# Two conv buffers, early weights, shared norm tiles and moved weight casts in a two-layer kernel on eight cores

**Profile.** One profiled execution on the slowest core, in us unless ns is written; L12 is line 12 of the kernel. 1 busy time (PEld: TensorE's weight loads), 2 busy tenths in 40 slices (PEclk: granted clock), 3 DMA queues, 4 the chain that ended last, 5 costly groups with the idle time before them and its releaser, 6 DMA issues.

```text
span 3253.8 us, 40908 instructions; the slowest of 8 cores (3226.8 to 3253.8 us)
## 1 busy us (share of the span) xinstructions
PE 2198.2 (68%) x12592; PEld 1101.9 (34%) x12592; DVE 2422.0 (74%) x2189; ACT 1686.2 (52%) x2478; POOL 1257.1 (39%) x682
## 2 busy tenths in 40 slices
PE   5777776978899996434665665566665565766656
PEld 2333333433344443212333333233333233333323
DVE  6877776623232425369999988999989999999958
ACT  2576765322122122534665795555965569756533
POOL 1111100101000001015665777566676667787810
PEclk9999998989899998666877788778787878877878
DMA  6442422599333995620000022000130001110062
GB/s 147 43 46 25 45 23 42 85 187 154 104 115 91 194 169 123 216 76 4 14 14 14 32 52 48 13 14 10 59 75 14 14 12 59 40 26 4 4 193 85
DMA packets 184723, 218.39 MB, mean 67 GB/s; under 512 B 112608, under 2 KB 114848, under 8 KB 182400
## 3 DMA queue, kind: packets, MB, share of 16 engines
q0 software_dynamic: 121904, 84.54, 19.6%
q1 hardware_dynamic: 62608, 131.24, 12.7%
HBM read 246.55 MB, written 55.57 MB: 93 GB/s over the span
## 4 chain that ended last, share of the span: by engine, by line
DVE 32%; PE 29%; issue 17%; ACT 9%; DMA 7%; POOL 4%; DVEq 1%; SPq 1%; ACTq 0%; POOLq 0%
DVE H L1800 12%; DVE XC L1767 4%; POOL HC L1379 4%; PE PS L1009 4%; PE PS L1024 3%; PE PS L994 3%; PE PS L1041 3%; DMA SW3H<-wfsc 3%; PE PS L997 3%; PE PS L1487 3%; DMA x_spill<-XL 3%; ACT DA L1690 2%; ACT DIAG L1666 2%; PE PS L536 2%; PE PS L1558 2%
## 5 line engine op out<-in xcount | busy, mean ns | idle before, releaser
L1379 POOL TENSOR_TENSOR HC<-H,CREP 128x1024 bf16<-128x1024 bf16 x512 | 1110.2, 2188 | 551.8 <-DVE H L1800 349.4
L1558 PE MATMUL PS<-DIAG,UT 128*128 128x128 bf16 x4096 | 389.0, 251 | 475.0 <-DVE H L1800 470.6
L1690 ACT ACTIVATE DA<-DT,ACOL 128x1024 bf16<-128x1024 bf16 x512 | 578.0, 1144 | 192.8 <-DVE H L1800 192.1
L1800 DVE TENSOR_TENSOR_SCAN H<-DA,CARRY,PS 128x1024 bf16<-128x1024 bf16 x256 | 581.6, 2326 | 41.9 <-POOL HC L1379 18.6
L1800 DVE TENSOR_TENSOR_SCAN H<-DA,ZEROB,PS 128x1024 bf16<-128x1024 bf16 x256 | 583.7, 2327 | 29.4 <-POOL HC L1379 9.5
L1558 PEld LDWEIGHTS PS<-DIAG,UT 128*128 128x128 bf16 x4096 | 317.4, 114 | 719.8 <-issue 700.1
L1568 PE MATMUL PS<-HC,EYEB 128*128 128x512 bf16 x1024 | 379.1, 459 | 110.5 <-DVE XS L1811 66.3
L1487 PE MATMUL PS<-HLN,WIN 128*128 128x512 bf16 x1024 | 306.6, 441 | 62.8 <-ACT SPR L1676 23.4
L1087 DVE SCALAR_TENSOR_TENSOR XTM<-PS,XTM 128x1024 f32<-128x1024 f32 x48 | 58.7, 1222 | 236.7 <-PE PS L1041 138.6
L536 PE MATMUL PS<-ZLN,WHD 128*128 128x512 bf16 x768 | 191.6, 397 | 3.9 <-ACT HH L636 2.7
L1060 ACT ACTIVATE H1B<-PS,FB 128x512 f32<-128x512 f32 x64 | 44.0, 688 | 289.8 <-PE PS L997 289.7
(11 more groups left out here) (232 smaller groups left out, 3634.9 us busy)
## 6 DMA issues: line engine op xcount, KB each, us to landing
W1E<-L_ffn_w POOLq DMA_DIRECT2D x8, 2048.0 KB, 25.4
SW1H<-wfsc SPq DMA_DIRECT2D x64, 256.0 KB, 5.4
SW3H<-wfsc SPq DMA_DIRECT2D x64, 256.0 KB, 5.5
W2E<-L_ffn_w POOLq DMA_DIRECT2D x8, 2048.0 KB, 30.3
WIN<-wmsc SPq DMA_DIRECT2D x64, 256.0 KB, 2.6
CREP<-bc_rows SPq DMA_DIRECT2D x16, 1024.0 KB, 4.7
XTM<-x_in SPq DMA_DIRECT2D x8, 1024.0 KB, 14.6
wfsc<-L_ffn_sw POOLq DMA_DIRECT2D x32, 256.0 KB, 10.8
```

Source lines behind the costliest of these rows:

```text
L1379: g.tensor_mul(HC[m % 3][:], H[m % 4][:], CREP[:, n * L:(n + 1) * L]).then_inc(hc_p, 1)
L1558: mm = t.matmul(P2[m % 2][:, b * 128:(b + 1) * 128], UT[u % 2][:, b * 128:(b + 1) * 128], DIAG[:, o:o + 128], start=True, stop=True)
L1690: s.activation(DA[m % 4][:], DT[u % 2][:], AF.Exp, scale=ACOL[c // 2][:, dt * N + n:dt * N + n + 1]).then_inc(da_ok, 1)
L1800: v.tensor_tensor_scan(H[m % 4][:], DA[m % 4][:], P2[m % 2][:, :], ZEROB[:, 0:1] if c % 2 == 0 else CARRY[:, k:k + 1], ALU.mult, ALU.add). ...
```

**Timings so far.**

| what | before |
|---|---|
| median of 3 runs | 3263.71 us (3255.63 to 3381.54) |
| the profiled execution's own time | 3255.38 us |
| its span, slowest core | 3253.8 us (cores 3226.8 to 3253.8) |
| busy PE / DVE / ACT / POOL | 2198.2 / 2422.0 / 1686.2 / 1257.1 us |
| shared feed-forward passes | 634 to 1042 us of the span |
| experts | 1043 to 1282 us |
| norm and first chunk up to the first scan | 1282 to 1438 us |

**Task.**

```python
# layer 0
x = x + L0_attn(layernorm(x))   # 16 heads, out = (scores / norm) @ H, then @ Wo
x = x + L0_ffn(layernorm(x))    # shared SwiGLU (1024 -> 2048 -> 1024) and 8 hashed experts
# layer 1
x = x + L1_attn(layernorm(x))   # two scans (forward, backward) over 2048 tokens:
...
xz = h @ Win; x, z = split(xz)
x = silu(causal_conv4(x, Wconv) + bconv)
dt = softplus((x @ Wx)[:, :32] @ Wdt + bdt)
h_t = exp(dt * A) * h_t-1 + dt * B * x          # 16 states for each of 1024 channels
y = (sum(h_t * C) + Dp * x) * silu(z); out = y @ Wout
...
x = x + L1_ffn(layernorm(x))    # int8-quantized x @ rhs, with scales by row and by column
```

**Modification.** The casts of the scan's weights are issued with the pairs of heads, five with each pair from the second on. The rhs is quantized at expert updates 20 to 27 instead of 24 to 31. ScalarE makes the eight even norm tiles, VectorE the eight odd ones, ahead of its normed tiles XA. The first two weight tiles of the scan get a place of their own (WIN moves out of the region that shares memory with HT) and are loaded ahead of the normed stores; the six others no longer wait for these stores. The first chunk has two buffers XZB and two XC. The pair of statistics instructions, written out in five places before, becomes one helper with one semaphore; two other semaphores are merged with neighbours.

```diff
+        WIN = [M.tile(f"WIN{i}", KT * 128, BF16) for i in range(2)]
         par_end = M.top
...
-        WIN = [M.tile(f"WIN{i}", KT * 128, BF16) for i in range(2)]
...
+        EX = Map(nc, spl_at, M.top)
+        XZBS = [XZB, EX.tile("XZB2", L + 4, F32)]
+        EX = Map(nc, h_at, M.top)
+        XCS = [XC, EX.tile("XC2", L, F32)]
...
+        def row_stats(v, x, bn, mv, done):
+
+            v.bn_stats(bn[:, 0:6], x[:, 0:512]).then_inc(bn_v, 1)
+            v.bn_stats(bn[:, 6:12], x[:, 512:1024]).then_inc(bn_v, 1)
+            bn_count[0] += 2
+            v.wait_ge(bn_v, bn_count[0])
+            v.bn_aggr(mv, bn[:]).then_inc(done, 1)
...
                 for oa, ia in fsc_jobs[hp * 4:(hp + 1) * 4]:
                     g.dma_start(out=oa, in_=ia).then_inc(fsc_done, 16)
+                if hp >= 1:
+                    for oa, ia in wsc_jobs[(hp - 1) * 5:hp * 5]:
+                        g.dma_start(out=oa, in_=ia).then_inc(wsc_done, 16)
...
-            for oa, ia in wsc_jobs:
-                g.dma_start(out=oa, in_=ia).then_inc(wsc_done, 16)
...
-                if n >= 24:
-                    rhs_quantize(n - 24)
+                if 20 <= n < 28:
+                    rhs_quantize(n - 20)
...
+            y.wait_ge(ey_mm, 32)
+            y.wait_ge(wsc_done, 16 * len(wsc_jobs))
+            for dt in range(2):
+                y.dma_start(out=WIN[dt][:], in_=dram(WSC[0], dt * 131072, [[1024, 128], [128, 8], [1, 128]])).then_inc(win_in[dt], 16)
             for n, k in enumerate(MORDER):
                 y.wait_ge(xa_ok, n + 1)
...
-            for n in range(8):
+            for n in range(0, 8, 2):
                 h_tile(n)
             s.wait_ge(mlg_in, 32)
             for n in range(8):
-                h_tile(8 + n)
+                if n % 2 == 0:
+                    h_tile(8 + n)
                 h_evict(n)
...
+            v.wait_ge(mn_v, 3)
+            v.wait_ge(rs_out, 16)
+            for i in range(2):
+                v.wait_ge(qr_out[i], 16 * 4)
+            for n in range(1, 16, 2):
+                k = MORDER[n]
+                v.tensor_scalar(HT[n][:], xt(k), RS2[:, k:k + 1], NM2[:, k:k + 1], ALU.mult, ALU.add).then_inc(hv_ok, 1)
...
-            y.wait_ge(wsc_done, 16 * len(wsc_jobs))
             y.wait_ge(hln_ok, 16)
-            for i in range(3):
-                y.wait_ge(xa_out[i], 16 * (6 if i == 0 else 5))
...
-            for dt in range(KT):
+            for dt in range(2, KT):
                 load_win("x", 0, dt)
+            for i in range(3):
+                y.wait_ge(xa_out[i], 16 * (6 if i == 0 else 5))
...
+                xzb = XZBS[dt % 2] if c == 0 else XZB
+                if c == 0 and i >= 2:
+                    s.wait_ge(cv_op, 4 * (i - 1))
+                elif c >= 1:
                     s.wait_ge(cv_op, 4 * i)
...
+            x_evict(0, 0)
             for dt in range(KT):
-                x_evict(0, dt)
+                if dt + 1 < KT:
+                    x_evict(0, dt + 1)
                 x_silu(0, dt)
...
+                xzb, xc = (XZBS[dt % 2], XCS[dt % 2]) if c == 0 else (XZB, XC)
+                if c == 0 and i >= 2:
+                    v.wait_ge(xs_ok, i - 1)
+                elif c >= 1:
                     v.wait_ge(xs_ok, i)
```

More of the change, by code:

```diff
@@ L208, in build_program @@
         HC = [M.tile(f"HC{i}", L, BF16) for i in range(3)]
+        h_at = M.top
         H = [M.tile(f"H{i}", L, BF16) for i in range(4)]
+        spl_at = M.top
         SPL = M.tile("SPL", L, F32)
@@ L245, in blk @@
             return buf[:, kt * w + c0: kt * w + c0 + n]
+        bn_v = sem("bn_v")
+        bn_count = [0]
+        def row_stats(v, x, bn, mv, done):
[4 more added lines that the diff above has]
+            v.bn_aggr(mv, bn[:]).then_inc(done, 1)
         eye_in = sem("eye_in")
@@ L284, in build_program @@
         at_in = sem("at_in")
-        wphi_zero = sem("wphi_zero")
         bphi_ok = sem("bphi_ok")
-        lx_st = sem("lx_st")
         lx_mv = sem("lx_mv")
@@ L294, in build_program @@
         z_ad = sem("z_ad")
-        z_st = sem("z_st")
         z_mv = sem("z_mv")
@@ L316, in latent_gpsimd @@
                             allow_slow_non_contiguous=True).then_inc(at_in, 16)
-            g.wait_ge(wphi_zero, 1)
+            g.wait_ge(consts, 2)
             for h in range(2):
@@ L322, in latent_vector @@
         def latent_vector(v):
-            v.memset(WPHIF[:], 0.0).then_inc(wphi_zero, 1)
+            v.memset(WPHIF[:], 0.0).then_inc(consts, 1)
             def x_stats(k):
@@ L328, in x_stats @@
                     v.wait_ge(lx_mv, k - 3)
[L329 to L332, removed]
+                row_stats(v, xt(k), BNS[k % 2], MVA[:, 2 * k:2 * k + 2], lx_mv)
             def x_apply(k):
@@ L348, in z_add @@
                 v.wait_ge(z_ad, k + 1)
[L349 to L352, removed]
+                row_stats(v, ZN[k % 8], BNS[2 + k % 2], MVB[:, 2 * k:2 * k + 2], z_mv)
             def z_apply(k):
@@ L787, in build_program @@
         wo_ev = sem("wo_ev")
-        ly_st = sem("ly_st")
         ly_mv = sem("ly_mv")
@@ L856, in attnout_vector @@
                 v.wait_ge(wo_ev, k + 1)
[L857 to L860, removed]
+                row_stats(v, xt(k), BNS[k % 2], MVA[:, 2 * k:2 * k + 2], ly_mv)
                 if k >= 1:
@@ L882, in build_program @@
         rm_v = sem("rm_v")
-        rt_mm = sem("rt_mm")
         rs_v = sem("rs_v")
@@ L890, in build_program @@
         rs_out = sem("rs_out")
-        mx_st = sem("mx_st")
         mx_mv = sem("mx_mv")
@@ L1031, in ffn_tensor @@
                         mm = t.transpose(P2[3][:, jt * 128:(jt + 1) * 128], RMX[:, jt * 128:(jt + 1) * 128], EYEF[:])
-                    mm.then_inc(rt_mm, 1)
+                    mm.then_inc(rr_mm, 1)
                 t.wait_ge(w2_in[e % 2], 16 * (e // 2 + 1))
@@ L1071, in ffn_scalar @@
                 if e in (4, 5):
-                    s.wait_ge(rr_mm, e - 3)
+                    s.wait_ge(rr_mm, e - 2)
                     s.copy((RSREP0 if e == 4 else RIREP)[:], P2[3][:, :]).then_inc(rr_s, 1)
@@ L1116, in rhs_scale @@
             def rhs_scale():
-                v.wait_ge(rt_mm, 1)
+                v.wait_ge(rr_mm, 1)
                 v.reduce_max(MSC[:, 0:8], P2[3].rearrange("p (a b) -> p a b", a=8), axis=AX).then_inc(rs_v, 1)
@@ L1127, in rhs_quantize @@
                 v.wait_ge(rr_s, 2)
-                v.wait_ge(rr_mm, 2)
+                v.wait_ge(rr_mm, 3)
                 if kt >= 1:
@@ L1149, in ffn_vector @@
                     b = BNS[stat % 4]
[L1150 to L1153, removed]
+                    row_stats(v, xt(tile), b, MVB[:, 2 * tile:2 * tile + 2], mx_mv)
                     stat += 1
@@ L1158, in ffn_vector @@
                     rhs_scale()
-                if n >= 24:
-                    rhs_quantize(n - 24)
+                if 20 <= n < 28:
+                    rhs_quantize(n - 20)
         mlg_in = sem("mlg_in")
+        win_in = [sem(f"win_in{i}") for i in range(2)]
         mn_s = sem("mn_s")
@@ L1169, in build_program @@
         ht_ok = sem("ht_ok")
+        hv_ok = sem("hv_ok")
         ht_mm = sem("ht_mm")
@@ L1244, in mnorm_tensor @@
                 half, kt = divmod(n, KT)
-                t.wait_ge(ht_ok, 8 * (half + 1))
+                t.wait_ge(ht_ok, 4 * (half + 1))
+                t.wait_ge(hv_ok, 4 * (half + 1))
                 if n < 4:
@@ L1266, in build_program @@
         zeros_ok = sem("zeros_ok")
-        win_in = [sem(f"win_in{i}") for i in range(2)]
         c_in = [sem(f"c_in{i}") for i in range(4)]
@@ L1624, in x_evict @@
                 s.wait_ge(w_mm, job + 1)
-                if i >= 1:
+                xzb = XZBS[dt % 2] if c == 0 else XZB
+                if c == 0 and i >= 2:
+                    s.wait_ge(cv_op, 4 * (i - 1))
+                elif c >= 1:
                     s.wait_ge(cv_op, 4 * i)
@@ L1628, in x_evict @@
                     s.wait_ge(w_ev, JOB["x", c - 1, dt] + 1)
-                s.copy(XZB[:, 0:3], ZERO3[:, 0:3] if c % 2 == 0 else TAIL[:, dt * 3:dt * 3 + 3]).then_inc(xz_s, 1)
-                s.copy(XZB[:, 3:3 + L], src[:, :]).then_inc(xz_s, 1)
+                s.copy(xzb[:, 0:3], ZERO3[:, 0:3] if c % 2 == 0 else TAIL[:, dt * 3:dt * 3 + 3]).then_inc(xz_s, 1)
+                s.copy(xzb[:, 3:3 + L], src[:, :]).then_inc(xz_s, 1)
                 s.wait_ge(xz_s, 2 * i + 1)
@@ L1636, in x_silu @@
                 s.wait_ge(cv_op, 4 * (i + 1))
-                s.activation(XS[c % 2][:, dt * L:(dt + 1) * L], XC[:], AF.Silu,
+                s.activation(XS[c % 2][:, dt * L:(dt + 1) * L], (XCS[dt % 2] if c == 0 else XC)[:], AF.Silu,
                              bias=MBC[c // 2][:, dt:dt + 1]).then_inc(xs_ok, 1)
@@ L1761, in conv @@
                 v.wait_ge(xz_s, 2 * (i + 1))
-                if i >= 1:
+                xzb, xc = (XZBS[dt % 2], XCS[dt % 2]) if c == 0 else (XZB, XC)
+                if c == 0 and i >= 2:
+                    v.wait_ge(xs_ok, i - 1)
```

(16 more changed lines are left out.)

**Forecast.** Three bounds: TensorE starved of weights, SyncE's in-order stores behind spills, and DVE idling on one conv buffer. Savings of 48 + 28 + 14 = 90 us from about 3258 gave 3168 us, 8 times in 10 between 3130 and 3212.

**After the run.** The edit saved 2.5% of the run time.

The changed kernel takes 3177.55 us in the median (before 3259.67 us, runs beside it); the ratio is 0.9752, with a 95% interval of 0.9726 to 0.9778: faster by 2.5%. Medians take in a few executions in which one half of the cores ran at a lower clock; ratios leave these out. The profiled execution took 3176.02 us, its slowest core 3174.5 us (before 3253.8 us). The mean over the eight cores' spans fell by 73.4 us, the slowest by 79.3 us.

A forecast was written before the change was run, and what follows sets the result against it.

The forecast's parts named there:

- The weight casts moved out of the feed-forward stage: First two shared feed-forward passes: moving the scan's 34 weight casts to the pairs of heads regains 48 of 62 us lost.
- The norm stage: Between experts and first convolution: earlier rhs quantization, shared norm tiles and early weights together save 28 us.
- give some of it back: Norm stage: DVE's eight norm tiles ahead of the stores return part of the gain; net 28 us, no separate size.
- Two conv buffers: First chunk: a second buffer removes DVE's idle time between convolutions, about 2 us for each of seven tiles, 14 us.
- Late weights of the heads: Pairs of heads: twelve casts instead of seven delay weight loads, 15 us for seven pairs, 105 us; kernel near 3273 us.
- The scan was to be unchanged: Scan behind the first chunk's convolutions: claimed unchanged, so it adds nothing to the sum.
- the first term: Shared feed-forward passes: the 48 us expected from moving the scan's weight casts to the pairs of heads.
- the two others: The 28 us expected before the first convolution and the 14 us from two buffers in the first chunk.

**Why the prediction was right, and which terms were off.**

The kernel got 2.5% faster, and the forecast (3168 us, 3130 to 3212) held it at 3177.55 us. **The main cause of the outcome is three separate waits, each taken away by one part of the change: TensorE's wait for weight loads that shared the DMA engines with the casts (28.5 us), the wait of the norm stage for stores that stood behind the spills (32.4 us), and VectorE's wait for the one conv buffer (18.6 us).** Each comes back when that part alone is undone. Times are means over the eight cores.

- *The weight casts moved out of the feed-forward stage were to give 48 of the 62 us that TensorE lost there.* They gave 28.5 us: the four shared passes went from 394.0 to 365.5 us, and back to 395.4 us with the casts alone put back (ratio to the kernel before 0.9826 instead of 0.9752). The mechanism, DMA engines shared with the weight loads, was right; the term was mis-sized twice. The 62 us were read from the slowest core, whose stretch was 409.0 us, while the eight cores lay between 384.5 and 409.0 us; over all eight the first two passes lost 48.5 us (28.1 and 20.4). On that core the stretch did fall by 42.2 us, to 366.8. And 14 us were left for the other loads of that time, where pass one alone still loses 19.8 us (77.7 against 57.9 us); pass two lost nothing more. With one of these loads, that of the first expert's second weights, issued later, the stretch fell by another 8 us.
- *The norm stage was to give 28 us, mainly by the order of SyncE's work.* It gave 32.4 us (78.6 to 46.2 us from the last expert product to the first convolution). With the rhs quantized late again it takes 72.7 us, since the spills then stand between the last store of the rhs and the stores of the normed tiles. What that place costs is the transfer of the spills, and not the time to issue them: on the eight cores of one execution before, the issue took 10.9 to 18.7 us and the wait 24.1 to 28.6 us, and it was longest on the two cores with the shortest issue. All norm tiles on ScalarE cost 6.9 us, the first weights loaded late 7.8 us. The three add up to 41.2 us, more than the stretch lost. The timeline before gives a reason for most of it, though no run undoes two parts at once: there ScalarE was done with the norm 13 us before the last normed store landed, so its 6.9 us were hidden. The forecast let the eight norm tiles on VectorE "give some of it back"; on balance they give 6.9 us.
- *Two conv buffers were to give 14 us, 2 us for each of seven tiles.* They gave 18.6 us: tiles start 4.83 us apart instead of 7.33 us, with VectorE busy throughout. That is 2.5 us for each of six steps and 3.6 us for the first, which before also held a table load of ScalarE (1.28 us). The 3.69 us of idle time that the forecast read belong to this first step; in the six others it was 2.41 us. With one buffer put back alone the tiles take 59.1 us (before 58.9 us).
- *Late weights of the heads were the way to the other side, 105 us.* Nothing of it came: heads and attention output took 491.8 us before and 491.5 us after. The forecast had the DMA engines busy in only every other slice of that stage; the page has them at 2 to 4 tenths in each. In slices of 10 us they were busy for about 15 of each pair's 51 us, and after for about 27, so the room was there. The loads of the heads' weights landed later (7.8 to 12.7 us after their issue instead of 4.3 to 6.7), but before they were needed.
- *The scan was to be unchanged.* From first to last scan it took 5.8 us longer (1649.0 to 1654.8 us). In six kernels with one part of the change undone or altered, whose scans are the same instructions, it took 1650.4 to 1655.8 us, and single cores of one run lie as much as 19 us apart (1644.3 to 1663.0 us), so part of this may be chance; the cause was not tried and stays open.

The three stretches sum to 79.5 us where 90 us were forecast; less the scan's 5.8 us this is about the 73 us that the mean of the spans shows. The metric is the slowest core, whose span fell by 79.3 us, since the core that was slowest before had lost most by the casts. That the forecast came within 10 us of the time is in part luck: the first term was 19.5 us too high, the two others together 9.0 us too low.

**What to carry to other kernels.**

A transfer that is not urgent belongs where the DMA engines idle, not where it is convenient to issue; find that place by the slices of the DMA row, and look at the landing times of the urgent loads beside it (here 5 us without the casts, 10 to 15 us beside them). An engine that issues DMAs in program order makes every later one wait for the earliest that is not ready, so move the late producer forward before the queue is reordered; and count what stands ahead by the bytes that must move, not only by the time to issue them. Where the time lost by contention is read from one core, look at the others before it is put into a sum.

**What the runs showed of the hardware.**

Casts from DRAM to DRAM on GpSimd's queue slowed the cores unequally: the same stretch took 384.5 to 409.0 us on the eight cores of one execution, and 388.4 to 408.0 us with the casts put back, but not on the same cores (core 4 was the slowest before with 409.0 us, core 0 with the casts put back with 408.0 us). Without them it took 363.9 to 367.7 us.

Issuing a spill of 512 KB took SyncE between 0.32 and 1.43 us: sixteen of them took 21.6 to 21.7 us on each of the eight cores after, 10.9 to 18.7 us before. This time did not set how soon the next store landed: before, it was 27.3 to 31.7 us from the first spill's issue to the tile that waited for that store, least on the two cores with the longest issue, with the DMA engines moving 354 to 363 GB/s on the slowest of them.

TensorE's products run at the lower of its two clock levels (1.2 of 2.4 GHz) behind some waits. In pass one after, behind 5.29 us of idle time, the granted clock was 0.50 from 670 to 673 us, and eight products took 3.38 us instead of 1.73; TensorE was busy from 670.08 us on, and from 674 us to the next wait the clock was 1.00 again. At the start of the pass, 643 to 649 us, it was 0.50 as well, behind 4.04 us of idle time and sixteen transposes.
